# Cross attention in a decoder layer: router logits computed with tokens on the rows, from another PSUM bank, behind the next turn's first scores

## The chip, the cores and the metric

The kernel runs on one core of a Trainium2 chip. A core has a matrix engine (TensorE, PE in the profile, with its weight loads listed apart as PEld), a vector engine (VectorE, DVE), a scalar engine (ScalarE, ACT), GpSimd (POOL) and a queue engine that issues DMAs (SyncE, SP). Each runs its own instruction stream; they meet at semaphores. The metric is the device time of one execution in microseconds, median of the runs.

## The reference

One pre-norm decoder layer on x of shape (16, 256, 512): self-attention, cross attention with a context, and a mixture of 8 experts with top-2 routing. The cross attention and the router, which the change touches, are:

```
theta_x = einsum('ld,bdt->btl', theta_w, input2) + theta_b     # input2 = context
phi_x   = einsum('ld,bdt->blt', phi_w, input1) + phi_b[:, None]
scores  = einsum('btl,bls->bts', theta_x, phi_x)
p       = softmax(scores, axis=-1)
g_x     = einsum('ld,bdt->btl', g_w, input1) + g_b
t_x     = einsum('bts,bsl->blt', p, g_x)
h       = relu((t_x - mu) * rsqrt(var + eps) * ln_gamma + ln_beta)
w_t     = einsum('ol,blt->bot', out_w, h) + out_b[None, :, None]
x       = x + w_t + input2
xr      = layernorm(x)
probs   = softmax(xr @ Wg, axis=-1)                            # Wg: 512 x 8, the router logits are xr @ Wg
```

The arithmetic is float32. The kernel makes each product with three matmuls: an operand is split into a rounded part (hi) and the rest (lo), and hi·hi, hi·lo and lo·hi are added up in PSUM (`split_passes`, lines 100 to 104, which is why the matmuls carry the lines 102, 103 and 104).

## The kernel before, in words

The stages follow one another: constants, qkv projection, self-attention, cross attention, routing, experts. The change lies in `stage_cross` (line 843). It walks the 16 batches in 8 turns of two; the two batches of a turn are called chains (c = 0 and 1). Each chain has four PSUM banks of 128 x 512, `bank[c][0..3]`. Each engine's program is written by hand as front, middle and tail, and `turns` (line 898) strings them: front(0), then a hardware loop over middle(j), tail(j, True) for j = 0 to 6, then middle(7) and tail(7, False). The tail of turn j also does the front of turn j + 1, interleaved (`ahead`).

In the middle, PE makes the four 128 x 512 tiles of the scores of a chain (banks 3, 0, 1, 2 in this order, `SCORE_BANK`), DVE takes the row maximum of each (line 1088), ACT the exponential (1009), DVE divides by the sum (1094, 1096), PE transposes the probabilities (1252), ACT and DVE split them into hi and lo (1015, 1110), PE multiplies by g. DVE's own order is: the four maxima of chain 0; then for each tile the maximum of chain 1 followed by the normalisation of chain 0; then the normalisations of chain 1. PE's transposes wait until all four tiles of a chain are normalised.

In the tail come the layer norm over the whole tile, the output projection, the residual, and the norm of the rows (1179). PE transposes the normed rows of each chain into banks 0 and 1 (1286), ACT makes the hi part (1039) and DVE the lo part (1187) of this turned x3. DVE makes the lo part of theta of the next turn (1069) just before line 1187.

Then the router logits. The two parts of the 512 x 8 router weights are the stationary operand (8 columns), and the turned x3 of 256 tokens moves through: 4 x 3 = 12 matmuls of 256 columns per chain into 8 rows of bank 0. ACT copies the 8 x 256 result to SBUF (1043), PE transposes it in two pieces of 8 x 128 into bank 1 (1301), so that tokens lie on the rows, and DVE copies 128 x 16 logits out (1192). The scores of the next turn for a chain may not write banks 0 to 2 before both copies of that chain are done (waits at lines 1241 and 1242).

Of the kernel before, what the change touches and what calls it, by code (L numbers as in the profile page):

```python
# [19 lines left out]
P = 128  # L20
B, S, D = 16, 256, 512
NT = B * S // P
TPB = S // P
# [25 lines left out]
def wait_apart(eng, sem, value, passed, start=ONE):  # L49

    if not (isinstance(value, int) and value <= 0):
        eng.wait_ge(sem, start + value).then_inc(passed, 1)
# [790 lines left out]
def stage_cross(nc, io, t):  # L843
# [10 lines left out]
    with Scope(nc) as s:  # L854
# [6 lines left out]
        R2 = [s.sb(f"cx_r2_{c}", [P, 6, D], F32R) for c in range(CB)]  # L861
        R3 = [s.sb(f"cx_r3_{c}", [P, 4, D], F32R) for c in range(CB)]
        prob = [s.sb(f"cx_prob{c}", [P, NTT, D]) for c in range(CB)]
        lgT = [s.sb(f"cx_lgT{c}", [E, TPB, P]) for c in range(CB)]
        bank = [[s.ps(f"cx_bank{c}_{i}", [P, 512]) for i in range(4)] for c in range(CB)]
        st6 = s.sb("cx_st6", [P, CB, TPB, 6])
        mv = s.sb("cx_mv", [P, CB, TPB, 2])
# [13 lines left out]
        ctx_loaded = [s.sem(f"ctx_loaded{c}") for c in range(CB)]  # L881
        stored = [s.sem(f"cx_stored{c}") for c in range(CB)]
        names = ("xin", "ctx_hi", "ctx_lo", "ctx_res", "xin_hi", "xin_lo", "theta", "phi", "g", "theta_hi", "theta_lo",
                 "phi_hi", "phi_lo", "g_hi", "g_lo", "scores", "neg_max", "exp", "rinv", "norm", "turned",
                 "pT_hi", "pT_lo", "tx", "tx_kept", "row_stats", "row_moments", "row_sq", "row_m2", "all_moments",
                 "gmv", "gsq", "gvar", "gve", "grstd", "centred", "scaled", "h_hi", "h_lo", "out", "x2", "stats",
                 "moments", "eps", "rstd", "xn3", "x3T", "x3_hi", "x3_lo", "lgT", "lgT_kept", "logits",
                 "logits_kept", "passed_dve", "passed_pe", "passed_pool")
        sm = {n: s.sem("cx_" + n) for n in names}
        s.credit()  # L890
        block = s.ctx.enter_context(nc.Block())
        steps = B // CB
# [5 lines left out]
        def turns(eng, front, middle, tail):  # L898

            front(0)  # L900
            with eng.Fori(0, steps - 1) as j:
                middle(j)
                tail(j, True)
            middle(steps - 1)
            tail(steps - 1, False)

        @block.sync
        def _(sp):
# [62 lines left out]
        def _(act):  # L971
# [45 lines left out]
            def tail(j, ahead):  # L1017
                for c in chains:
                    n = CB * j + c
                    act.wait_ge(sm["tx"], ONE + n + 1)  # L1020
                    act.activation(prob[c][:, 0, :], bank[c][0][:], ACT.Identity, bias=t["g_b"][:])\
                        .then_inc(sm["tx_kept"], 1)
                    if ahead:
                        xin_hi(j + 1, c)
                if ahead:
                    ctx_hi(j + 1)
                    latent_hi(j + 1, "phi")
                for c in chains:
                    n = CB * j + c
                    act.wait_ge(sm["scaled"], ONE + n + 1)  # L1030
                    act.activation(R3[c][:, 0, :], prob[c][:, 2, :], ACT.Relu).then_inc(sm["h_hi"], 1)
                if ahead:
                    latent_hi(j + 1, "g")
                    latent_hi(j + 1, "theta")
                for c in chains:
                    n = CB * j + c
                    for u in range(TPB):
                        act.wait_ge(sm["x3T"], ONE + TPB * n + u + 1)
                        act.activation(R3[c][:, u, :], bank[c][u][:], ACT.Copy).then_inc(sm["x3_hi"], 1)
                for c in chains:  # L1040
                    n = CB * j + c
                    act.wait_ge(sm["lgT"], ONE + n + 1)
                    act.activation(lgT[c][:], bank[c][0][0:E, 0:TPB * P].rearrange("e (u n) -> e u n", u=TPB),
                                   ACT.Copy).then_inc(sm["lgT_kept"], 1)

            turns(act, front, middle, tail)

# [1 line left out]
        def _(dve):  # L1049
# [26 lines left out]
            def front(j):  # L1076
# [4 lines left out]
                for name in ("phi", "g", "theta"):  # L1081
                    latent_lo(j, name)

            def middle(j):
                def maximum(c, i):
                    n = CB * j + c
                    dve.wait_ge(sm["scores"], ONE + NTT * n + i + 1)
                    dve.tensor_reduce(nmx[:, c, i:i + 1], bank[c][SCORE_BANK[i]][:], AX.X, ALU.max, negate=True)\
                        .then_inc(sm["neg_max"], 1)

                def normalise(c, i):
                    n = CB * j + c
                    dve.wait_ge(sm["exp"], ONE + NTT * n + i + 1)
                    dve.reciprocal(rinv[:, c, i:i + 1], rsum[:, c, i:i + 1]).then_inc(sm["rinv"], 1)
                    dve.wait_ge(sm["rinv"], ONE + NTT * n + i + 1)
                    dve.tensor_scalar(prob[c][:, i, :], prob[c][:, i, :], rinv[:, c, i:i + 1], None, ALU.mult)\
                        .then_inc(sm["norm"], 1)

                for i in range(NTT):
                    maximum(0, i)  # L1100
                for c in chains:
                    for i in range(NTT):
                        if c + 1 < CB:
                            maximum(c + 1, i)
                        normalise(c, i)
                for c in chains:
                    n = CB * j + c
                    for i in range(NTT):
                        dve.wait_ge(sm["pT_hi"], ONE + NTT * n + i + 1)
                        dve.tensor_tensor(R1[c][:, NTT + i, :], bank[c][i][:], f32(R1[c][:, i, :]), ALU.subtract)\  # L1110
                            .then_inc(sm["pT_lo"], 1)

            def tail(j, ahead):
# [69 lines left out]
                for c in chains:  # L1183
                    n = CB * j + c
                    for u in range(TPB):
                        dve.wait_ge(sm["x3_hi"], ONE + TPB * n + u + 1)
                        dve.tensor_tensor(R3[c][:, 2 + u, :], bank[c][u][:], f32(R3[c][:, u, :]),
                                          ALU.subtract).then_inc(sm["x3_lo"], 1)
                for c in chains:
                    n = CB * j + c  # L1190
                    wait_apart(dve, sm["logits"], n + 1, sm["passed_dve"])
                    dve.tensor_copy(t["logits"][:, bass.ds(TPB * n, TPB), :],
                                    bank[c][1][:, 0:TPB * E].rearrange("p (u e) -> p u e", u=TPB))\
                        .then_inc(sm["logits_kept"], 1)

            turns(dve, front, middle, tail)

        @block.tensor
        def _(pe):
# [29 lines left out]
            def front(j):  # L1229
                phi(j)  # L1230
                g(j)
                theta(j)

            def middle(j):
                for c in chains:
                    n = CB * j + c
                    pe.wait_ge(sm["theta_lo"], ONE + n + 1)
                    pe.wait_ge(sm["phi_lo"], ONE + n + 1)
                    for i in range(NTT):
                        if i == 1:  # L1240
                            wait(pe, sm["lgT_kept"], n + 1 - CB)
                            wait(pe, sm["logits_kept"], n + 1 - CB)
                        m = split_passes(pe, bank[c][SCORE_BANK[i]][:],
                                         (R2[c][:, 0, i * P:(i + 1) * P], R2[c][:, 1, i * P:(i + 1) * P]),
                                         (R2[c][:, 2, :], R2[c][:, 3, :]))
                        m.then_inc(sm["scores"], 1)
                for c in chains:
                    n = CB * j + c
                    for i in range(NTT):
# [14 lines left out]
            def tail(j, ahead):  # L1264
# [16 lines left out]
                for c in chains:  # L1281
                    n = CB * j + c
                    for u in range(TPB):
                        pe.wait_ge(sm["xn3"], ONE + TPB * n + u + 1)
                        for k in range(KD):
                            m = pe.transpose(bank[c][u][:, k * P:(k + 1) * P], prob[c][:, u, k * P:(k + 1) * P],
                                             t["ident"][:])
                        m.then_inc(sm["x3T"], 1)
                for c in chains:
                    n = CB * j + c  # L1290
                    pe.wait_ge(sm["x3_lo"], ONE + TPB * (n + 1))
                    for k in range(KD):
                        m = split_passes(pe, bank[c][0][0:E, 0:TPB * P].rearrange("e (u n) -> e u n", u=TPB),
                                         [w[:, k, :] for w in t["router_w"]],
                                         [R3[c][:, q:q + TPB, k * P:(k + 1) * P] for q in (0, 2)], k == 0, k == KD - 1)
                    m.then_inc(sm["lgT"], 1)
                for c in chains:
                    n = CB * j + c
                    wait_apart(pe, sm["lgT_kept"], n + 1, sm["passed_pe"])
                    for u in range(TPB):  # L1300
                        m = pe.transpose(bank[c][1][:, u * E:(u + 1) * E], lgT[c][:, u, :], t["ident"][0:E, 0:E])
                    m.then_inc(sm["logits"], 1)

            turns(pe, front, middle, tail)
# [538 lines left out]
```

## Time and profile before

| | us |
|---|---|
| median of 3 runs | 3100.88 (3097.79 to 3101.97) |
| the profiled execution | 3099.93 |
| its span in the trace | 3098.2 |
| cross attention, scores of turn 0 to the end of turn 7 | 744.93 to about 1134.3 |

The profiled execution took 1.7 us more than the span of its trace, and it is 0.95 us below the median. Times in the rows are microseconds from the start of the span unless they are called ns. A row of a timeline has start, length, engine, line, operation, output and inputs, the count of merged instructions and, in brackets, the idle time of the engine before it with what ended it. PEclk is the granted clock of TensorE as a share of 2.4 GHz; at 0.50 it is the lower level, 1.2 GHz.

### The profile page before, as it was taken

How to read it: one execution, taken by the hardware profiler on the slowest of the kernel's cores; microseconds unless marked ns; L12 is line 12 of the kernel's file. 1: busy time of each engine (PE TensorE's matmuls, PEld its weight loads, DVE VectorE, ACT ScalarE, POOL GpSimd, SP SyncE). 2: the span in 40 equal slices, each digit the busy share in tenths (PEclk: the TensorE clock that was granted, in tenths of full speed). 3: DMA queues.
4: the chain of work that ended last, by engine and by line, in shares of the span. 5: the costliest groups of instructions: out<-in, count | busy, mean ns of one | idle time of the engine just before them, and what ended most of it. 6: DMA issues, size and time to landing. Idle time of an engine off the chain costs nothing.

```text
span 3098.2 us, 46522 instructions
## 1 busy us (share of the span) xinstructions
PE 2804.7 (91%) x16538; PEld 2355.9 (76%) x16538; DVE 1327.8 (43%) x2273; ACT 887.2 (29%) x1637; POOL 846.1 (27%) x1123
## 2 busy tenths in 40 slices
PE   6989999997787740799999999999999999999998
PEld 6855555476676630699999999999999999999997
DVE  6756777577888862113213213223223223223111
ACT  1126666623444422112112112112112112112110
POOL 4546777512222317201111110110210210210110
PEclk9999999998988965799999999999999999999999
DMA  3102222341212114203203213212112212122110
GB/s 103 41 2 39 46 46 46 60 112 46 81 42 80 61 39 106 66 20 105 79 25 109 73 45 95 66 58 88 60 59 85 64 65 86 55 72 82 37 48 20
DMA packets 97119, 194.60 MB, mean 63 GB/s; under 512 B 22126, under 2 KB 23822, under 8 KB 96848
## 3 DMA queue, kind: packets, MB, share of 16 engines
q1 hardware_dynamic: 75168, 131.85, 14.8%
q0 software_dynamic: 21808, 60.65, 6.3%
q8 instruction: 113, 1.85, 0.2%
q14 instruction: 30, 0.25, 0.0%
HBM read 148.77 MB, written 38.94 MB: 61 GB/s over the span
## 4 chain that ended last, share of the span: by engine, by line
PE 59%; issue 2%; DMA 1%; DVE 0%; POOL 0%; ACT 0%; SPq 0%; DVEq 0%; POOLq 0%
PE ex_hid L1709 29%; PE ex_acc L102 9%; PE ex_acc L103 9%; PE ex_acc L104 9%; PE ex_xb L1679 1%; DMA ex_raw<-in_w_tiles_dram 1%; DVE ex_w_l L1611 0%; ACT ex_w_h L1580 0%; DVE ex_w_l L1614 0%; DMA ex_ys<-xn_dram,ex_rows_in 0%; POOL out_dram L1561 0%; SPq L1507 0%; DMA ex_ys<-slot_table_dram 0%; ACT ex_w_h L1582 0%; DVE ex_ys L1622 0%
## 5 line engine op out<-in xcount | busy, mean ns | idle before, releaser
L1630 DVE SCALAR_TENSOR_TENSOR ex_h0l<-ex_hid,ex_h0h 128x640 fp32r<-128x640 f32 x128 | 105.6, 825 | 690.5 <-ACT ex_h0h L1589 683.2
L1630 DVE SCALAR_TENSOR_TENSOR ex_h1l<-ex_hid,ex_h1h 128x640 fp32r<-128x640 f32 x128 | 105.6, 825 | 613.8 <-ACT ex_h1h L1589 562.6
L1589 ACT ACTIVATE ex_h0h<-ex_hid 128x640 fp32r<-128x640 f32 x128 | 90.3, 706 | 739.0 <-PE ex_hid L1709 726.5
L1589 ACT ACTIVATE ex_h1h<-ex_hid 128x640 fp32r<-128x640 f32 x128 | 90.3, 706 | 737.7 <-PE ex_hid L1709 705.4
L652 DVE TENSOR_REDUCE at_nb<-at_ring 128x2 f32<-128x512 f32 (+1 forms) x384 | 246.9, 686 | 121.7 <-PE at_ring L758 121.7
L1525 POOL COPY ex_gi<-ex_slot_gather 128x1 int32 (+1 forms) x84 | 16.4, 196 | 904.9 <-PE ex_xb L1679 896.7
L102 PE MATMUL ex_acc<-ex_w_h,ex_h1h 128*128 128x512 f32 x640 | 254.8, 398 | 0.0
L102 PE MATMUL ex_acc<-ex_w_h,ex_h0h 128*128 128x512 f32 x640 | 253.4, 396 | 0.0
L103 PE MATMUL ex_acc<-ex_w_l,ex_h0h 128*128 128x512 f32 x640 | 250.3, 391 | 0.0
L103 PE MATMUL ex_acc<-ex_w_l,ex_h1h 128*128 128x512 f32 x640 | 250.2, 391 | 0.0
L104 PE MATMUL ex_acc<-ex_w_h,ex_h1l 128*128 128x512 f32 x640 | 249.8, 390 | 0.0
L104 PE MATMUL ex_acc<-ex_w_h,ex_h0l 128*128 128x512 f32 x640 | 249.5, 390 | 0.0
L590 ACT ACTIVATE at_pT<-at_st 128x512 f32<-128x512 f32 x384 | 210.4, 609 | 128.0 <-PE at_st L768 127.8
L1709 PE MATMUL ex_hid<-ex_xT0h,ex_w_h 128*128 128x320 f32 x1024 | 234.6, 310 | 3.2 <-issue 1.7
L1709 PE MATMUL ex_hid<-ex_xT0l,ex_w_h 128*128 128x320 f32 x1024 | 234.3, 310 | 0.0
L1709 PE MATMUL ex_hid<-ex_xT0h,ex_w_l 128*128 128x320 f32 x1024 | 234.2, 310 | 0.0
L1709 PE MATMUL ex_hid<-ex_xT1h,ex_w_l 128*128 128x320 f32 x1024 | 233.4, 309 | 0.0
L1709 PE MATMUL ex_hid<-ex_xT1l,ex_w_h 128*128 128x320 f32 x1024 | 233.3, 309 | 0.0
L1709 PE MATMUL ex_hid<-ex_xT1h,ex_w_h 128*128 128x320 f32 x1024 | 232.7, 308 | 0.0
L1561 POOL DMA_INDIRECT out_dram<-ex_ys,ex_rows_out x80 | 89.5, 1118 | 519.3 <-DVE ex_ys L1622 504.4
L1709 PEld LDWEIGHTS ex_hid<-ex_xT0h,ex_w_h 128*128 128x128 f32 x1024 | 176.9, 189 | 14.9 <-issue 3.6
L1709 PEld LDWEIGHTS ex_hid<-ex_xT1h,ex_w_h 128*128 128x128 f32 x1024 | 176.4, 188 | 10.0
(271 smaller groups left out, 5980.0 us busy)
## 6 DMA issues: line engine op xcount, KB each, us to landing
ex_raw<-in_w_tiles_dram SPq DMA_DIRECT2D x256, 256.0 KB
x_in<-in_x_dram SPq DMA_DIRECT2D x32, 256.0 KB
act<-at_raw SPq DMA_DIRECT2D x128, 64.0 KB
at_recb<-o_rec_dram SPq DMA_DIRECT2D x16, 512.0 KB
k<-in_x_dram SPq DMA_DIRECT2D x32, 256.0 KB, 2.7
cx_ctx<-in_ctx_dram SPq DMA_DIRECT2D x16, 512.0 KB
out_dram<-cx_res SPq DMA_DIRECT2D x16, 512.0 KB
xn_dram<-cx_prob SPq DMA_DIRECT2D x16, 512.0 KB
```

The source lines that it names most:

```text
L102: eng.matmul(out, lhs[0], rhs[0], start=first, stop=False, **kw)
L103: eng.matmul(out, lhs[0], rhs[1], start=False, stop=False, **kw)
L104: return eng.matmul(out, lhs[1], rhs[0], start=False, stop=last, **kw)
L590: act.activation(pT[slot][:], st[n % 3][:], ACT.Exp).then_inc(sm["probs"], 1)
L652: dve.tensor_reduce(nb[e][:, r, p % 2, heads, qb], bank(e, f"s{n}")[:].rearrange("p (h k) -> p h k", h=heads.stop - heads.start), AX.X, AL ...
L1525: pool.tensor_copy(gi[r][:], slot_gather[:, bass.ds(n, 1)]).then_inc(sm["idx_col"], 1)
L1561: pool.indirect_dma_start(io["out_rows"][:, :], bass.IndirectOffsetOnAxis(rows_out[:, i:i + 1], 0), ys[:, i, :], None, bounds_check=B * S ...
L1589: act.activation(h[f % 2][0][:], hid[:, :, 0:HB], ACT.Relu).then_inc(sm["h_hi"], 1)
L1630: dve.scalar_tensor_tensor(h[f % 2][1][:], hid[:, :, 0:HB], 0.0, f32(h[f % 2][0][:]), ALU.max, ALU.subtract).then_inc(sm["h_lo"], 1)
L1679: q = pe.transpose(bank[:, k * P:(k + 1) * P], source[:, k * P:(k + 1) * P], t["ident"][:])
L1709: i = pe.matmul(hid[:, z, 0:HB], w1[a][:, f, k, :], xT[b][q][:, k, z * HB:(z + 1) * HB], start=k == 0 and a + q == 0, stop=k == KD - 1 and ...
```

## The change

The logits are computed the other way round: the turned x3 of 128 tokens is the stationary operand (128 columns) and the router weights move (8 columns). The result has tokens on the rows at once, so ACT's copy and PE's small transposes go, with the buffer and two of the semaphore steps. Per chain it is 2 x 4 x 3 = 24 matmuls. They write bank 2 instead of banks 0 and 1. The first of the four score tiles of both chains of the next turn (bank 3) is issued ahead of them, in the tail; `middle` makes tiles 1 to 3 only. DVE's copy of the logits moves from the end of the tail into the next middle, between the third and the fourth maximum of chain 0 (after the last turn it stands alone), and PE waits for that copy before the fourth score tile of a chain, which writes bank 2. The loop's first pair, middle(0) and tail(0, True), is written out ahead of the loop.

```diff
         def turns(eng, front, middle, tail):
             front(0)
-            with eng.Fori(0, steps - 1) as j:
+            middle(0)
+            tail(0, True)
+            with eng.Fori(1, steps - 1) as j:
                 middle(j)
                 tail(j, True)
...
-                for c in chains:
-                    n = CB * j + c
-                    act.wait_ge(sm["lgT"], ONE + n + 1)
-                    act.activation(lgT[c][:], bank[c][0][0:E, 0:TPB * P].rearrange("e (u n) -> e u n", u=TPB),
-                                   ACT.Copy).then_inc(sm["lgT_kept"], 1)
...
+            def keep_logits(j):
+                for c in chains:
+                    n = CB * j + c
+                    wait_apart(dve, sm["logits"], n + 1, sm["passed_dve"])
+                    dve.tensor_copy(t["logits"][:, bass.ds(TPB * n, TPB), :],
+                                    bank[c][2][:, 0:TPB * E].rearrange("p (u e) -> p u e", u=TPB))\
+                        .then_inc(sm["logits_kept"], 1)
...
                 for i in range(NTT):
+                    if i == NTT - 1 and has_group(j):
+                        keep_logits(j - 1)
                     maximum(0, i)
...
-                for c in chains:
-                    n = CB * j + c
-                    wait_apart(dve, sm["logits"], n + 1, sm["passed_dve"])
-                    dve.tensor_copy(t["logits"][:, bass.ds(TPB * n, TPB), :],
-                                    bank[c][1][:, 0:TPB * E].rearrange("p (u e) -> p u e", u=TPB))\
-                        .then_inc(sm["logits_kept"], 1)
...
                 theta(j)
+                scores(j, 0)
-            def middle(j):
+            def scores(j, *some):
                 for c in chains:
                     n = CB * j + c
                     pe.wait_ge(sm["theta_lo"], ONE + n + 1)
                     pe.wait_ge(sm["phi_lo"], ONE + n + 1)
-                    for i in range(NTT):
-                        if i == 1:
-                            wait(pe, sm["lgT_kept"], n + 1 - CB)
+                    for i in some:
+                        if i == NTT - 1:
                             wait(pe, sm["logits_kept"], n + 1 - CB)
                         m = split_passes(pe, bank[c][SCORE_BANK[i]][:], ...)
-                        m.then_inc(sm["scores"], 1)
+                        m.then_inc(scored[i > 0], 1)
+            def middle(j):
+                scores(j, *range(1, NTT))
...
+                if ahead:
+                    scores(j + 1, 0)
                 for c in chains:
                     n = CB * j + c
                     pe.wait_ge(sm["x3_lo"], ONE + TPB * (n + 1))
-                    for k in range(KD):
-                        m = split_passes(pe, bank[c][0][0:E, 0:TPB * P].rearrange("e (u n) -> e u n", u=TPB),
-                                         [w[:, k, :] for w in t["router_w"]],
-                                         [R3[c][:, q:q + TPB, k * P:(k + 1) * P] for q in (0, 2)], k == 0, k == KD - 1)
-                    m.then_inc(sm["lgT"], 1)
-                for c in chains:
-                    n = CB * j + c
-                    wait_apart(pe, sm["lgT_kept"], n + 1, sm["passed_pe"])
                     for u in range(TPB):
-                        m = pe.transpose(bank[c][1][:, u * E:(u + 1) * E], lgT[c][:, u, :], t["ident"][0:E, 0:E])
+                        for k in range(KD):
+                            m = split_passes(pe, bank[c][2][:, u * E:(u + 1) * E],
+                                             [R3[c][:, q + u, k * P:(k + 1) * P] for q in (0, 2)],
+                                             [w[:, k, :] for w in t["router_w"]], k == 0, k == KD - 1)
                     m.then_inc(sm["logits"], 1)
```

## Rows read from the trace of the kernel before

**Rows 1.** Page, busy us of each engine, share of the span, instructions.
```profile
PE 2804.7 (91%) x16538; PEld 2355.9 (76%) x16538; DVE 1327.8 (43%) x2273; ACT 887.2 (29%) x1637; POOL 846.1 (27%) x1123
```

**Rows 2.** Stretches, turns 1 and 2: length, busy of PE, PEld, DVE, ACT, POOL, clock.
```profile
794.90:842.86 47.96, 37.80 (x213) 31.50 (x213) 42.61 (x87) 23.32 (x44) 14.17 (x12) 0.93 0.16 61
842.86:893.84 50.98, 40.38 (x212) 33.47 (x213) 43.02 (x87) 23.85 (x44) 14.13 (x12) 0.87 0.19 66
```

**Rows 3.** Waits of DVE, 744.93 to 1134.3: us in total, times, longest.
```profile
DVE logits L1192 <- PE cx_bank L1301: 27.9, 16, 3.9
DVE cx_nmx L1088 <- PE cx_bank L104: 6.2, 7, 0.9
```

**Rows 4.** Timeline of PE, end of turn 4 (lower clock).
```profile
984.11 1.97 PE L1286 MATMUL cx_bank<-ident,cx_prob 128*128 128x128 f32 x8 [0.48 <-DVE cx_prob L1179]
987.08 0.38 PE L102 MATMUL cx_bank<-cx_r,router_w_hi 128*8 128x256 f32 x1 [1.00 <-DVE cx_r L1187]
...
991.38 0.28 PE L104 MATMUL cx_bank<-cx_r,router_w_lo 128*8 128x256 f32 x1
...
992.83 0.47 PE L102 MATMUL cx_bank<-cx_r 128*128 128x512 f32 x1 [0.36 <-issue]
```

**Rows 5.** Timeline of PE, end of turn 1 (full clock).
```profile
838.75 0.28 PE L102 MATMUL cx_bank<-cx_r,router_w_hi 128*8 128x256 f32 x1 [1.86 <-DVE cx_r L1187]
...
841.41 0.28 PE L104 MATMUL cx_bank<-cx_r,router_w_lo 128*8 128x256 f32 x1
...
842.86 0.47 PE L102 MATMUL cx_bank<-cx_r 128*128 128x512 f32 x1 [0.36 <-issue]
```

**Rows 6.** Timeline of DVE, end of turn 4.
```profile
984.43 1.40 DVE L1069 SCALAR_TENSOR_TENSOR cx_r<-cx_bank,theta_b_col,cx_r 128x512 fp32r<-128x512 f32 x2
985.75 2.48 DVE L1187 TENSOR_TENSOR cx_r<-cx_bank,cx_r 128x512 fp32r<-128x512 f32 x4
992.14 0.17 DVE L1192 COPY logits<-cx_bank 128x16 f32 x1 [3.92 <-PE cx_bank L1301]
...
993.80 2.76 DVE L1088 TENSOR_REDUCE cx_nmx<-cx_bank 128x1 f32<-128x512 f32 x4 [0.91 <-PE cx_bank L104]
```

**Rows 7.** Timeline of DVE, end of turn 1.
```profile
837.42 2.48 DVE L1187 TENSOR_TENSOR cx_r<-cx_bank,cx_r 128x512 fp32r<-128x512 f32 x4
...
843.82 3.43 DVE L1088 TENSOR_REDUCE cx_nmx<-cx_bank 128x1 f32<-128x512 f32 x5 [0.91 <-PE cx_bank L104]
```

**Rows 8.** Stretches, end of turn 4, columns as in rows 2.
```profile
984.00:987.00 3.00, 1.97 (x8) 1.57 (x8) 3.00 (x7) 1.49 (x3) 1.00 (x1) 0.50 0.87 330
987.00:990.60 3.60, 3.52 (x17) 2.18 (x18) 1.22 (x3) 0.37 (x1) 3.60 (x2) 0.50 0.22 27
990.70:992.80 2.10, 1.44 (x12) 0.90 (x10) 0.26 (x2) 0.37 (x1) 0.00 (x0) 1.00 0.71 217
```

**Rows 9.** Timelines of the weight loads (PEld), five places.
```profile
967.93 0.19 PEld L103 LDWEIGHTS cx_bank<-g_w_lo,cx_r 128*128 128x128 f32 x1
968.04 0.19 PEld L104 LDWEIGHTS cx_bank<-g_w_hi,cx_r 128*128 128x128 f32 x1
...
991.15 0.09 PEld L103 LDWEIGHTS cx_bank<-cx_r,router_w_hi 128*8 128x8 f32 x1
...
964.82 0.30 PEld L1268 LDWEIGHTS cx_bank<-cx_pmv,avg 128*128 128x128 f32 x2 [2.19 <-DVE cx_pmv L1127]
...
400.66 0.42 PEld L755 LDWEIGHTS at_ring<-at_ks,at_qs 48*128 48x128 f32 x4
...
950.45 6.43 PEld L1252 LDWEIGHTS cx_bank<-ident,cx_prob 128*128 128x128 f32 x32 [3.33 <-DVE cx_prob L1096]
```

**Rows 10.** Timeline of DVE, end of turn 7.
```profile
1130.66 0.69 DVE L1187 TENSOR_TENSOR cx_r<-cx_bank,cx_r 128x512 fp32r<-128x512 f32 x1 [0.16 <-ACT cx_r L1039]
...
1134.05 0.17 DVE L1192 COPY logits<-cx_bank 128x16 f32<-128x16 f32 x1 [0.42 <-PE cx_bank L1301]
```

**Rows 11.** Timeline of DVE, start of turn 0.
```profile
745.79 0.75 DVE L1069 SCALAR_TENSOR_TENSOR cx_r<-cx_bank,theta_b_col,cx_r 128x512 fp32r<-128x512 f32 x1 [0.92 <-ACT cx_r L991]
```

More of the change, by code:

```diff
@@ L863, in stage_cross @@
         prob = [s.sb(f"cx_prob{c}", [P, NTT, D]) for c in range(CB)]
-        lgT = [s.sb(f"cx_lgT{c}", [E, TPB, P]) for c in range(CB)]
         bank = [[s.ps(f"cx_bank{c}_{i}", [P, 512]) for i in range(4)] for c in range(CB)]
@@ L883, in stage_cross @@
         names = ("xin", "ctx_hi", "ctx_lo", "ctx_res", "xin_hi", "xin_lo", "theta", "phi", "g", "theta_hi", "theta_lo",
-                 "phi_hi", "phi_lo", "g_hi", "g_lo", "scores", "neg_max", "exp", "rinv", "norm", "turned",
+                 "phi_hi", "phi_lo", "g_hi", "g_lo", "first_scores", "scores", "neg_max", "exp", "rinv", "norm", "turned",
                  "pT_hi", "pT_lo", "tx", "tx_kept", "row_stats", "row_moments", "row_sq", "row_m2", "all_moments",
                  "gmv", "gsq", "gvar", "gve", "grstd", "centred", "scaled", "h_hi", "h_lo", "out", "x2", "stats",
-                 "moments", "eps", "rstd", "xn3", "x3T", "x3_hi", "x3_lo", "lgT", "lgT_kept", "logits",
+                 "moments", "eps", "rstd", "xn3", "x3T", "x3_hi", "x3_lo", "logits",
                  "logits_kept", "passed_dve", "passed_pe", "passed_pool")
         sm = {n: s.sem("cx_" + n) for n in names}
+        scored = (sm["first_scores"], sm["scores"])
         s.credit()
@@ L905, in turns, with has_group @@
             tail(steps - 1, False)
+        def has_group(j):
+            return not isinstance(j, int) or j > 0
         @block.sync
@@ L1086, in maximum @@
                     n = CB * j + c
-                    dve.wait_ge(sm["scores"], ONE + NTT * n + i + 1)
+                    dve.wait_ge(scored[i > 0], ONE + ((NTT - 1) * n + i if i else n + 1))
                     dve.tensor_reduce(nmx[:, c, i:i + 1], bank[c][SCORE_BANK[i]][:], AX.X, ALU.max, negate=True)\
@@ L1188, in tail @@
                                           ALU.subtract).then_inc(sm["x3_lo"], 1)
-                for c in chains:
-                    n = CB * j + c
-                    wait_apart(dve, sm["logits"], n + 1, sm["passed_dve"])
-                    dve.tensor_copy(t["logits"][:, bass.ds(TPB * n, TPB), :],
-                                    bank[c][1][:, 0:TPB * E].rearrange("p (u e) -> p u e", u=TPB))\
-                        .then_inc(sm["logits_kept"], 1)
             turns(dve, front, middle, tail)
+            keep_logits(steps - 1)
         @block.tensor
```

## The prediction, made before the change was run

> **What bounds the kernel now.** I read the page first, then the cross attention by turns, then the waits of DVE in it, then the timelines of PE and DVE around the router logits. Over the whole span PE is busy 91% [rows 1], but this average is made by the experts and the self-attention; the change touches only some 390 of 3098 us. In these, DVE has the most work: 42.6 to 43.0 us of a turn of 48.0 to 51.0 us [rows 2]. So DVE's order of work sets the turn, and what can be gained or lost is DVE's idle time. Most of it lies in one place: DVE waits 27.9 us in total for the small transposes of the logits, and 6.2 us right behind that for the first scores of the next turn [rows 3]. There PE is on the path, and DVE and ACT have nothing else.
>
> I measure that place from X, the start of the first x3 lo part (line 1187) of a turn. There are 7 such places between two turns. They come in two kinds, with the clock. At the end of turn 4 the array runs at 1.2 GHz from 984 to 990.6 and at 2.4 GHz behind it [rows 8]; the chain from X = 985.75 is: first router matmul at X + 1.33, 24 of them until X + 5.63, copy and transposes of both chains, first score matmul at X + 7.08 [rows 4], first maximum at X + 8.05 [rows 6]. At the end of turn 1 all is at full clock: router from X + 1.33 to X + 3.99, first score at X + 5.44 [rows 5], first maximum at X + 6.40 [rows 7]. The turns alternate, so four of the seven places are of the first kind (H) and three of the second (F); one long and one short turn stand in rows 2. Four maxima take 2.76 us, one 0.69 [rows 6]. So the first maximum of chain 1, from which on DVE works without a gap, starts at X + 10.8 (H) and X + 9.15 (F). I compare this point.
>
> **The change part by part.**
>
> Router matmuls. Away go 24 matmuls of 256 columns per turn. They cost 4.3 us in H and (841.41 - 838.75) = 2.66 us for 23 steps, 0.116 us each, in F. In come 2 x 24 = 48 matmuls of 8 moving columns, each with its own weight load of 128 columns. The trace has no such matmul. Nearest rows: the g projection, also with fresh 128-column loads of this data type, starts its loads 0.11 us apart, and a load record of 128 columns is 0.19 us long where one of 8 columns is 0.09 us, so 120 columns cost 0.10 us [rows 9]. The pair of line 1268, with 128-column loads and only 2 moving columns, has its loads (0.30 - 0.19) = 0.11 us apart [rows 9]. Both say that the load sets the pace, not the moving side. From below, loads of 48 rows in the self-attention stand (0.42 - 0.19) / 3 = 0.077 us apart; from above, 32 loads at the lower clock took 6.43 us, (6.43 - 0.23) / 31 = 0.20 us each [rows 9]. I take 0.111: 48 x 0.111 = 5.33 us, with the ends 3.7 and 9.6 us.
>
> First scores ahead. 6 matmuls of 512 columns, issued when PE would wait for x3 lo. Chain 1's theta lo part is ready at about X + 0.1 [rows 6]. At full clock, where a score matmul follows the other by 0.227 us (three in 0.68 us), they end by X + 1.4, just as the x3 lo parts of chain 0 are ready (X + 1.33): hidden. At the lower clock the transposes end at X + 0.1 (984.11 + 1.97, less the drain of the last) [rows 4] and the scores take twice as long, until X + 2.7, and the router starts 1.35 us later. What hides them is the idle time of 1.00 to 1.86 us in front of the router [rows 4, 5].
>
> Copy and transposes of the logits. Behind the last router matmul lie now 1.45 us (991.38 to 992.83, 841.41 to 842.86) until the first score [rows 4, 5]. 0.36 us of it is issue at the loop's end [rows 4] and stays, as do 0.28 us of the last matmul. So 0.8 us go, and with them ACT's copy, which lies in this chain.
>
> Path at full clock: X + 1.33, + 47 x 0.111 = X + 6.55 the last router matmul, + 0.64 = X + 7.2 the first matmul of score tile 1, + 0.96 (as from 992.83 to 993.80 [rows 4, 6]) = X + 8.15 the maximum of tile 1. The maximum of tile 0 was done meanwhile, which saves 0.69 us of DVE.
>
> Copy of the logits between the maxima. It is a new wait on the path. PE may not write tile 3 of chain 0 before DVE has copied the logits out of bank 2. DVE copies behind the maximum of tile 2, which ends at X + 9.52; + 0.17 for the copy [rows 6], + 0.15 for the register work and semaphore ahead and behind it (my estimate from the 0.1 us between DVE's end and PE's start at other places) = X + 9.85 the first matmul of tile 3, + 0.96 = X + 10.8 its maximum, + 0.69 = X + 11.5 the first maximum of chain 1. In between DVE makes the second copy and stands idle some 0.8 us. Before, PE had all four tiles ready without this turn-around. Behind the waiting score matmul in PE's queue are the tiles of chain 1; at 0.68 us each they stay ahead of DVE, which takes 1.2 us per maximum and normalisation.
>
> So F goes from 9.15 to 11.5, + 2.35 us; H goes from 10.8 to 11.5, + 0.7 us, or + 2.05 us if the scores ahead run at the lower clock. Sum over the places: 3 x 2.35 + 4 x (0.7 to 2.05) = 9.9 to 15.3 us.
>
> Ends of the stage. In turn 0 PE now makes tile 0 of chain 1 between the tiles 0 and 1 of chain 0, and waits for its theta lo part, which ends at 746.54 [rows 11]. Tile 1 of chain 0 starts 0.1 + 0.68 us behind that, at 747.3, and its maximum at 748.25, where it was about 747.15: + 1.1 us. In turn 7 nothing runs ahead; x3 lo of chain 1 is ready at 1131.35 and chain 0's routing starts at 1129.70, as now: + 5.33 + 0.5 = 1135.5 for the end of the copies, where it was 1134.2 [rows 10]: + 1.3 us.
>
> Unrolled turn. One more body of code for each engine and one loop end (0.36 us) less: 0 to 1 us for fetching; I take nothing. Exponential of tile 0 earlier: nothing waits for it. No DMA changes its place in the SP queue. The bytes moved are the same.
>
> A word on the clock ahead of the router. The 32 transposes from 950.45 run at half the rate throughout [rows 9]. The Trainium skill, "TensorE: Matmul & The Clock Gate", Part 4 (PE-mode transpose), says that transposes don't engage the full clock. By that rule the scores ahead would always find a low clock behind the transposes of x3, and the sum would be at its upper end. In this trace the three F places keep the full clock through the same transposes.
>
> Total: 9.9 to 15.3, + 1.1, + 1.3 = 12.3 to 17.7 us, middle 15. The span becomes 3098.2 + 15 = 3113, the profiled execution 3099.9 + 15 = 3114.9; on the median, which stands 0.95 us above it, 3116.
>
> **The rivals.**
>
> (B) The clock falls during the small matmuls. They move 8 columns each 0.111 us, 3 ns of streaming at 2.4 GHz; if such work doesn't hold the clock, a part of the router and the scores behind it run at 1.2 GHz. For it: in H the clock is down after PE's idle time with only 8 transposes [rows 4, 8], and at the top end each load takes 0.20 us [rows 9]. Against: PE is never without an instruction, and in H 256-column matmuls using only 8 columns of the array brought the clock back [rows 8]. Price per place: a quarter of the router at the lower clock, 12 x 0.1 = 1.4 us, and three score tiles of chain 0 (0.6 us more for the first, and 1.4 us more until the fourth maximum), 2 us: 3.4 x 7 = 24 us, so 3140; 3160 if the whole router falls.
>
> (C) The other side: the load doesn't bind. If a weight load were hidden fully and only the moving columns counted, 8 columns would cost, by (0.227 - 0.116) / 256 = 0.43 ns a column, about 0.02 us a matmul. The router then ends with x3 lo of chain 1 (X + 2.5) + 24 x 0.02 = X + 3.0, tile 1 follows at X + 3.6, the first maximum of chain 1 at X + 7.9: H - 2.9, F - 1.25, sum - 15.3; with + 1.1 and - 1.8 at the ends - 16 us, 3085. It decides from a spacing of about 0.072 us downwards (15 us / (8 x 48) = 0.039 us below 0.111). Against it stand both 0.11 us rows; for it only the 0.077 us of the 48-row loads, and this is nearly the break-even. The same page of the Trainium skill, section "Back-to-back issue gap", gives about 60 cycles for matmuls of up to 64 columns; by that rule 48 of them are an estimated 1.2 us, and it is this rival.
>
> (D) Near nothing: the loads overlap in part (0.077 to 0.085 us, which takes 10 to 13 us off), or the turns' new phase leaves the full clock in more places than now (an H turn is 3.0 us longer than an F turn [rows 2], of which 1.65 us lie in the place itself, so 1.35 us elsewhere; four of these are 5 us). Time about 3104.
>
> **How the numbers follow.** Likeliest forecast (A, 3116, own range 3109 to 3121): 0.45. B 0.28, C 0.12, D 0.15. 0.2% is 6.2 us, about what a measurement of this kernel can tell from no change. Slower by more: A 0.42, B 0.28, D 0.03, that is 0.73. Faster by more: C 0.11, D 0.02, that is 0.13. Within: 0.14. The range 3100 to 3142 leaves out C and the upper part of B, 0.18 in all.
>
> **What would show it.** The spacing of the 128-column loads in the router: 0.11 us (A), 0.2 us in part (B), under 0.07 us (C). The granted clock from the router to the scores: 1.00 (A), 0.50 (B). The first maximum of chain 1 at X + 11.5. A gap of 0.8 us on DVE between the copy and the fourth maximum, released by PE, and one of 1.3 us (X + 8.56 to X + 9.85) on PE ahead of tile 3, released by the copy. Turns of about 50 to 53 us. I am wrong in the mechanism if the turns get shorter, or if DVE has no gap there.

## The result, and the profile after

The changed kernel takes 3137.02 us (median of 4, 3130.99 to 3140.83), the kernel before 3099.34 us beside it; the ratio is 1.0123, with a 95% interval of 1.0105 to 1.0141. It is 37.7 us slower. The forecast was 3116 with an effect of 15 us; the measured effect is two and a half times that. The time is near the one that rival B gave (3140).

The page of the kernel after, answering to [rows 1], with the granted clock in the 40 slices of the span (tenths of 2.4 GHz):

```profile
PE 2863.4 (91%) x16698; PEld 2417.7 (77%) x16698; DVE 1324.9 (42%) x2273; ACT 883.1 (28%) x1621; POOL 836.9 (27%) x1123
...
PEclk9989999998787775699999999999999999999999
```

DVE has no more work than before (1324.9 against 1327.8 us); PE has 58.7 us more, in 160 instructions more. Instructions don't explain most of this: the 48 narrow matmuls of a turn (8 moving columns) would add 2.7 us a turn at 0.111 us each, some 21 us in 8 turns. The clock does, as the stretches show (length, busy of PE, PEld, DVE, ACT and POOL, clock; first a whole turn, then three parts of the place between two turns):

```profile
910.90:965.70 54.80, 47.49 (x234) 40.92 (x233) 42.36 (x86) 23.34 (x42) 14.12 (x12) 0.78 0.16 57
956.50:959.00 2.50, 2.50 (x23) 2.44 (x22) 1.49 (x3) 0.78 (x2) 2.50 (x2) 1.00 0.19 11
959.00:966.00 7.00, 7.00 (x32) 6.81 (x32) 0.00 (x0) 0.00 (x0) 0.87 (x1) 0.51 0.41 146
966.00:972.70 6.70, 5.84 (x14) 4.06 (x14) 4.11 (x10) 3.06 (x9) 0.00 (x0) 0.50 0.00 0
```

A turn takes 54.8 us, where it took 48.0 and 51.0 in turn, and its mean clock is 0.78, where it was 0.93 and 0.87 [rows 2]. The fall happens in the middle of the router matmuls, while PE shows no gap at all (7.00 of 7.00 us busy). PE's timeline, the same place:

```profile
956.75 0.17 PE L102 MATMUL cx_bank<-router_w_hi,cx_r 128*128 128x8 f32 x1
956.78 0.25 PE L103 MATMUL cx_bank<-router_w_lo,cx_r 128*128 128x8 f32 x1
956.89 0.25 PE L104 MATMUL cx_bank<-router_w_hi,cx_r 128*128 128x8 f32 x1
...
959.12 0.36 PE L103 MATMUL cx_bank<-router_w_lo,cx_r 128*128 128x8 f32 x1
959.34 0.36 PE L104 MATMUL cx_bank<-router_w_hi,cx_r 128*128 128x8 f32 x1
959.55 0.35 PE L102 MATMUL cx_bank<-router_w_hi,cx_r 128*128 128x8 f32 x1
...
964.46 0.35 PE L104 MATMUL cx_bank<-router_w_hi,cx_r 128*128 128x8 f32 x1
964.67 0.77 PE L102 MATMUL cx_bank<-cx_r 128*128 128x512 f32 x1
...
968.44 0.80 PE L102 MATMUL cx_bank<-cx_r 128*128 128x512 f32 x1 [0.86 <-DVE logits L1089]
```

The first router matmuls are 0.11 us apart, from 959.12 on they are 0.213 us apart, and the score matmuls behind them take 0.43 us each instead of 0.23. The router takes 7.9 us (956.75 to 964.67), where it took 2.7 or 4.3 us. What DVE sees of it, against [rows 6, 7]; X is 954.92:

```profile
954.92 2.47 DVE L1198 TENSOR_TENSOR cx_r<-cx_bank,cx_r 128x512 fp32r<-128x512 f32 x4
957.31 0.68 DVE L1097 TENSOR_REDUCE cx_nmx<-cx_bank 128x1 f32<-128x512 f32 x1
966.34 0.69 DVE L1097 TENSOR_REDUCE cx_nmx<-cx_bank 128x1 f32<-128x512 f32 x1 [8.35 <-PE cx_bank L104]
967.62 0.69 DVE L1097 TENSOR_REDUCE cx_nmx<-cx_bank 128x1 f32<-128x512 f32 x1 [0.59 <-PE cx_bank L104]
968.23 0.30 DVE L1089 COPY logits<-cx_bank 128x16 f32 x2
970.13 1.29 DVE L1097 TENSOR_REDUCE cx_nmx<-cx_bank 128x1 f32<-128x512 f32 x2 [1.60 <-PE cx_bank L104]
```

The maximum of tile 1 starts at X + 11.4, the fourth at X + 15.2, and the first maximum of chain 1 at X + 15.8, where it was X + 9.15 or X + 10.8. DVE's waits in the stage, which were 27.9 and 6.2 us [rows 3]:

```profile
DVE cx_nmx L1097 <- PE cx_bank L104: 72.0, 22, 8.4
DVE logits L1089 <- PE cx_bank L104: 6.1, 2, 4.5
```

34 us of waiting became 78. Measured from the first phi matmul to the last copy of logits, the cross attention takes 443.4 us (732.1 to 1175.5), where it took 402.6 (731.6 to 1134.2): 40.8 us more, and the span has 40.2 more. So nothing outside the stage matters. Of the 40.8, 35.3 lie between the X of turn 0 and that of turn 7 (375.6 against 340.4), 2.2 ahead of them, and 3.35 behind X of turn 7.

### The profile page after: what moved, and what is told of

It reads as the page before. It is cut to its first block, busy times and chain, and to the rows that moved or that the text cites. A ratio compares the mean times of both kernels' runs of the same rounds, so it can differ in the third digit from the quotient of the medians.

```text
span 3138.4 us, 46758 instructions
## 1 busy us (share of the span) xinstructions
PE 2863.4 (91%) x16698; PEld 2417.7 (77%) x16698; DVE 1324.9 (42%) x2273; ACT 883.1 (28%) x1621; POOL 836.9 (27%) x1123
## 4 chain that ended last, share of the span: by engine, by line
PE 58%; POOL 2%; issue 1%; DMA 0%; DVE 0%; ACT 0%; DVEq 0%; POOLq 0%
PE ex_hid L1716 29%; PE ex_acc L103 9%; PE ex_acc L102 9%; PE ex_acc L104 9%; POOL slot_table_dram L1539 2%; PE ex_xb L1686 1%; POOL out_dram L1568 0%; DMA ex_ys<-xn_dram,ex_rows_in 0%; DMA ex_ys<-slot_table_dram 0%; DMA slot_table_dram<-choice,choice_slot 0%; POOL ex_xg L1534 0%; POOL ex_ys L1549 0%; PE ex_acc L1686 0%; DVE ex_h0l L1637 0%; DVE ex_ys L1629 0%
## 5 line engine op out<-in xcount | busy, mean ns | idle before, releaser
L1568 POOL DMA_INDIRECT out_dram<-ex_ys,ex_rows_out x80 | 83.2, 1040 | 520.0 <-DVE ex_ys L1629 505.1
```

Of the source, the lines that this page charges most:

```text
L1568: pool.indirect_dma_start(io["out_rows"][:, :], bass.IndirectOffsetOnAxis(rows_out[:, i:i + 1], 0), ys[:, i, :], None, bounds_check=B * S ...
```

## The experiments

Three theories stood. N: the low clock comes from matmuls that move only 8 columns (narrow ones, in what follows). O: it comes from the new order (scores ahead, PE waiting for the copy). C: what costs is the copy of the logits between the maxima. The stage lengths below run from the first phi matmul to the start of the last copy of the logits in the profiled execution; by this measure the kernel before has 402.4 us and the changed one 443.2. This is of use because the start of the stage moves by up to 7 us between profiles (729.9 to 737.2).

**e1_wide.** The router matmuls move 128 columns (the same 8 columns 16 times over), with the same 48 loads; DVE's copy picks the first 8 of each 128 results.

```diff
-                            m = split_passes(pe, bank[c][2][:, u * E:(u + 1) * E],
+                            m = split_passes(pe, bank[c][2][:, u * P:(u + 1) * P].rearrange("p (r e) -> p r e", e=E),
                                              [R3[c][:, q + u, k * P:(k + 1) * P] for q in (0, 2)],
-                                             [w[:, k, :] for w in t["router_w"]], k == 0, k == KD - 1)
+                                             [w[:, k, :].unsqueeze(1).to_broadcast([P, P // E, E])
+                                              for w in t["router_w"]], k == 0, k == KD - 1)
```

> The changed kernel, with the router matmuls moving 128 columns in place of 8 (the same 8 weight columns 16 times over, by an access pattern of stride 0, into 128 columns of bank 2; the logits are the first 8). Same 48 weight loads, order and waits. Theory N (the low clock comes from matmuls that move only 8 columns): clock 1.00 through the router and the scores behind it, loads 0.11 us apart, router 5.3 us, gap of the fourth maximum about 0.9 instead of 1.6 us, time about 3114 (my first forecast, 15 us over before). Theory O (it comes from the new order, the scores ahead and the wait for the copy): no change, about 3137. Theory C (the copy between the maxima is what costs): no change, about 3137.

Measured: 3117.93 us (5 runs, 3114.52 to 3119.63), ratio to before 1.0059 (1.0045 to 1.0073), stage 423.6 us. The stretches of the router and of the scores behind it, then DVE at the same place, X = 943.56:

```profile
944.90:950.30 5.40, 5.40 (x48) 5.27 (x47) 1.74 (x3) 0.78 (x2) 3.62 (x2) 1.00 0.42 109
950.30:955.00 4.70, 3.84 (x20) 2.93 (x20) 2.38 (x6) 1.53 (x5) 0.00 (x0) 1.00 0.27 98
```

```profile
945.96 0.68 DVE L1097 TENSOR_REDUCE cx_nmx<-cx_bank 128x1 f32<-128x512 f32 x1
951.69 1.39 DVE L1097 TENSOR_REDUCE cx_nmx<-cx_bank 128x1 f32<-128x512 f32 x2 [5.05 <-PE cx_bank L104]
953.00 0.30 DVE L1089 COPY logits<-cx_bank 128x16 f32 x2
954.22 1.29 DVE L1097 TENSOR_REDUCE cx_nmx<-cx_bank 128x1 f32<-128x512 f32 x2 [0.93 <-PE cx_bank L104]
```

Sixteen times the moving columns, on the same loads, and the kernel is 19 us faster. The clock is 1.00 from the router to the last score tile, here and in the other six places between turns. This settles N against O and C for half of the loss: neither the order nor the waits differ here. It also shows the kernel on which the forecast was built: tile 1's maximum at X + 8.13 (forecast 8.15), the fourth at X + 10.66 (10.8), DVE's gap 0.93 us (0.8), PE's wait for the copy 0.86 us.

Behind the last turn the picture is another. The 48 matmuls of that router, with 128 moving columns too, follow each other without a gap from 1143.25 to 1153.34, each 0.213 us after the one before, at a clock of 0.50 from end to end:

```profile
1148.79 0.17 DVE L1089 COPY logits<-cx_bank 128x16 f32<-128x16 f32 x1 [3.88 <-PE cx_bank L104]
1153.90 0.17 DVE L1089 COPY logits<-cx_bank 128x16 f32<-128x16 f32 x1 [4.94 <-PE cx_bank L104]
```

There the clock was at 0.50 when the router began. So 128 columns kept a full clock in seven places, but did not bring a low one back in this one.

**e2_copy1.** The copy between the first and the second maximum.

```diff
-                    if i == NTT - 1 and has_group(j):
+                    if i == 1 and has_group(j):
                         keep_logits(j - 1)
```

> The changed kernel, with the copy of the logits between the first and the second maximum of chain 0 instead of the third and the fourth: DVE stands idle there anyway, and PE finds the copy done when it comes to the fourth tile. Theory N: the clock falls as before (0.50 from mid router), the gap of 1.6 us on DVE goes but PE's half-speed score tiles (1.28 us each against 0.69 per maximum) still hold DVE, so 1.0 to 1.3 us a turn: about 3129. Theory C: most of the 38 us goes, about 3105. Theory O: between, 3120 to 3130, if the clock stays up once PE does not wait.

Measured: 3137.45 us (4 runs, 3135.57 to 3140.87), ratio 1.0128 (1.0112 to 1.0143): no difference from the changed kernel, a miss for all three. DVE at X = 1007.16:

```profile
1017.34 0.17 DVE L1089 COPY logits<-cx_bank 128x16 f32 x1 [4.95 <-PE cx_bank L104]
1018.58 0.69 DVE L1097 TENSOR_REDUCE cx_nmx<-cx_bank 128x1 f32<-128x512 f32 x1 [1.07 <-PE cx_bank L104]
1019.86 0.69 DVE L1097 TENSOR_REDUCE cx_nmx<-cx_bank 128x1 f32<-128x512 f32 x1 [0.59 <-PE cx_bank L104]
1021.14 1.29 DVE L1097 TENSOR_REDUCE cx_nmx<-cx_bank 128x1 f32<-128x512 f32 x2 [0.59 <-PE cx_bank L104]
```

The edit does its work: the fourth maximum starts at X + 13.98 instead of X + 15.2, and each maximum now waits 0.59 us for a score tile at the lower clock. But this turn is 54.6 us long, against 54.8; 1.0 us of the 1.2 is lost again in the rest of the turn. Only the first three turns of the profile are shorter (53.2, 50.8 and 53.5 us from X to X). The stage is 6 us shorter there (437.0), and in the medians nothing is left. Why the rest of a turn lengthens I did not settle. C is refuted as the cause of the part that N explains; what the copy costs at full clock is seen in e5_wide_copy1.

**e3_noahead.** All four score tiles behind the router again.

```diff
             def front(j):
                 theta(j)
-                scores(j, 0)
...
             def middle(j):
-                scores(j, *range(1, NTT))
+                scores(j, *range(NTT))
...
-                if ahead:
-                    scores(j + 1, 0)
```

> The changed kernel, with the first score tiles not issued ahead of the router matmuls: all four tiles of a chain follow the router, as before the change. Theory N: the clock falls all the same; one more half-speed tile on the path (1.3 us) and its maximum, less 0.1 us in front of the router: 3137 + 7 x 1 = about 3144. Theory O: the clock stays up, router 5.3 us, about 3118 or less.

Measured: 3161.45 us (5 runs, 3158.88 to 3167.00), ratio 1.0203 (1.0189 to 1.0217), stage 465.8 us. The stretch of its router:

```profile
970.20:980.40 10.20, 10.20 (x45) 9.82 (x46) 0.25 (x1) 0.00 (x0) 1.61 (x1) 0.50 0.35 103
```

The direction is N's, the size is not: +24 us against the changed kernel where I expected +7. PE now comes to the router with a low clock, and in none of the seven places between turns do the narrow matmuls bring it back: all 48 run at 0.213 us, 10.3 us. The 256-column matmuls of the kernel before started at the same low level and had the full clock back within 3.6 us [rows 8]. In the changed kernel the scores ahead begin at the low clock too, and the clock rises while they run (from 0.57 us to 0.23 us a matmul):

```profile
954.90 0.78 PE L102 MATMUL cx_bank<-cx_r 128*128 128x512 f32 x1
955.47 0.51 PE L103 MATMUL cx_bank<-cx_r 128*128 128x512 f32 x1
955.82 0.39 PE L104 MATMUL cx_bank<-cx_r 128*128 128x512 f32 x1
956.05 0.40 PE L102 MATMUL cx_bank<-cx_r 128*128 128x512 f32 x1
```

So the scores ahead are the good part of the change: with them the router starts at full clock.

**e4_aheadonly.** The scores ahead and the written-out turn, with the old router, its copies and banks.

> The scores ahead alone: the changed kernel with the old router (24 matmuls of 256 columns, 8-column weights, banks 0 and 1), ACT's copy, the small transposes and DVE's copy at the end of the tail. Theory N: no narrow stream, so the clock is as in the kernel before; each turn saves the first maximum (0.69 us) on DVE where the scores ahead are hidden: about 3099 - 4 = 3095, between 3090 and 3103. Theory O: the clock falls more often than before, 3110 or more.

Measured: 3086.03 us (5 runs, 3085.13 to 3092.07), ratio 0.9965 (0.9951 to 0.9979), stage 392.6 us: faster than before by 12.6 us. PE at one place (X = 883.38):

```profile
885.11 0.28 PE L102 MATMUL cx_bank<-cx_r,router_w_hi 128*8 128x256 f32 x1
887.77 0.28 PE L104 MATMUL cx_bank<-cx_r,router_w_lo 128*8 128x256 f32 x1
...
889.33 0.47 PE L102 MATMUL cx_bank<-cx_r 128*128 128x512 f32 x1 [0.47 <-DVE logits L1095]
```

With the scores ahead the router takes 2.66 us here, as in the F places of before, and in all seven places the first copy of the logits comes at X + 5.0 to X + 5.2, so none has the long router of an H place (X + 6.4 there, X + 4.8 in F). This is more than the 4 us that I gave for the earlier maximum, and the time lies below the range that I expected.

**e5_wide_copy1.** The edits of e1 and e2 together.

> The changed kernel with both edits: 128 moving columns in the router matmuls, and the copy of the logits between the first and the second maximum. Against the wide one alone (3118) only the wait of the fourth score tile for the copy is gone. If that wait costs what the wide one shows (a gap of 0.93 us on DVE per turn), 7 x 0.93 = 6.5 us less: 3111. If the turn's clock takes it back (as with 8 columns, where the same edit moved nothing), 3116 to 3118.

Measured: 3102.26 us (11 runs, 3099.76 to 3106.93), ratio 1.0018 (1.0009 to 1.0027), stage 406.1 us. DVE at X = 939.79:

```profile
944.30 0.17 DVE L1089 COPY logits<-cx_bank 128x16 f32 x1 [1.44 <-PE cx_bank L104]
946.98 0.17 DVE L1089 COPY logits<-cx_bank 128x16 f32 x1 [2.50 <-PE cx_bank L104]
947.48 2.67 DVE L1097 TENSOR_REDUCE cx_nmx<-cx_bank 128x1 f32<-128x512 f32 x4 [0.33 <-PE cx_bank L104]
```

There the copies lie in DVE's idle time, and the other three maxima of chain 0 and the first of chain 1 run without a gap. This edit, which brought nothing with 8 columns, brings 14 us with 128, more than the 6.5 us expected (5.2 us over the kernel before beside it, where e1_wide is 19.3 over its own). In the profiles the stage is 17.5 us shorter. Some 8.5 us of it are in the places (the first maximum of chain 1 at X + 10.0 on the mean instead of X + 11.25). Another 4.5 us lie behind X of the last turn (7.8 us to the end of the last copy instead of 12.3): there the clock comes back during the first matmuls of the router, and the wait for the second copy is 2.50 us instead of 4.94. So a part of the gain is the clock's and not that of the wait. The other 4.5 us are spread over the stage, and I have no proof of their cause.

**e6_peel.** The kernel before, with its first turn written out ahead of the loop and nothing else.

> The kernel before, with only the first turn of the cross attention written out ahead of the loop. My sum: nothing, 3099, within 2 us. Rival: the longer code costs fetches on every engine, 3102 or more.

Measured: 3093.85 us (11 runs, 3089.95 to 3100.79) beside 3097.05 us of before, ratio 0.9991 (0.9982 to 1.0000), stage 399.7 us. The unrolled turn doesn't cost; it may bring 3 us, at the edge of what can be told.

**e7_late and e8_late_wide.** The router behind all score tiles of both chains, into bank 3, with 8 and with 128 moving columns. The core of the edit, which both share:

```diff
-    SCORE_BANK = (3, 0, 1, 2)
+    SCORE_BANK = (3, 2, 0, 1)
...
             def middle(j):
-                scores(j, *range(1, NTT))
+                scores(j, *range(NTT))
+                if has_group(j):
+                    router(j - 1, True)
```

> The changed kernel with the router matmuls (8 moving columns) moved behind all four score tiles of both chains, into bank 3 behind the exponential of tile 0; nothing issued ahead; the score tiles use the banks in the order 3, 2, 0, 1; the copy of the logits stands ahead of the last normalisation. PE stands idle there in the kernel before, 2.9 us a turn. DVE's maxima then follow x3 lo without a gap: 4 to 5.5 us a turn less than before. Theory N: the narrow matmuls drop the clock, the router takes up to 9 us where there is room for 4.6, and the transposes behind it are late: 3085 to 3105. If the narrow stream cost nothing in this place (PE idle there would drop the clock anyway), 3070.

> As the late router, but moving 128 columns in place of 8. Theory N: clock 1.00 through the router, 5.3 us against 4.6 us of room, the transposes 1 us late: 3099 - 7 x 4.7 + 7 x 1 + 2 = about 3075, and clearly faster than the late one with 8 columns. Rival: the columns don't matter there, both alike.

Measured: 3081.76 us (5 runs, 3076.11 to 3082.95), ratio 0.9945 (0.9932 to 0.9959) with 8 columns; 3069.65 us (5 runs, 3067.87 to 3076.38), ratio 0.9910 (0.9897 to 0.9924) with 128. Both beat both kernels, and both lie below what I expected (3085 to 3105 for theory N with 8 columns, about 3075 with 128). With 8 columns, two turns as stretches, and from PE's timeline the transposes behind the router in the first of them:

```profile
926.65:972.20 45.55, 41.33 (x233) 36.81 (x232) 42.43 (x88) 22.68 (x43) 14.20 (x12) 0.87 0.19 69
972.20:1018.76 46.56, 40.58 (x236) 36.34 (x234) 42.74 (x87) 23.11 (x43) 14.20 (x12) 0.90 0.19 68
```

```profile
938.10 5.38 PE L1278 MATMUL cx_bank<-ident,cx_prob 128*128 128x128 f32 x32
```

With 128 columns, the same two views, and DVE's maxima:

```profile
927.86:972.23 44.37, 38.18 (x235) 33.39 (x233) 41.99 (x87) 22.42 (x43) 14.19 (x12) 0.96 0.20 71
```

```profile
939.45 3.69 PE L1279 MATMUL cx_bank<-ident,cx_prob 128*128 128x128 f32 x32
```

```profile
927.86 2.47 DVE L1198 TENSOR_TENSOR cx_r<-cx_bank,cx_r 128x512 fp32r<-128x512 f32 x4
930.25 3.07 DVE L1097 TENSOR_REDUCE cx_nmx<-cx_bank 128x1 f32<-128x512 f32 x5
```

With 128 columns all maxima of chain 0 and the first of chain 1 follow x3 lo (X = 927.86) without a gap, and a turn of 44.4 us holds 42.0 us of DVE work: the wait is gone. It is gone with 8 columns too (X + 2.39 for the first maximum in both). Between the turns the router itself runs at 0.11 us a matmul in both, but for its first four or five matmuls in every second turn with 8 columns, and takes at most 5.7 us, not the 9 that I allowed for. The price of the 8 columns falls on what stands behind: 32 transposes take 5.38 us, in every second turn 6.4 to 6.5, where they take 3.69, and the whole kernel 12 us more. Behind the last turn the router runs at 0.213 us a matmul in both.

## Why the prediction was wrong, point by point

**The bound.** Right: DVE's work sets the turn (1324.9 us after, 1327.8 before), and what changed is its idle time at the one place, 34 us before and 78 after.

**The step that failed** is the path at full clock: I took 48 x 0.111 = 5.33 us for the router and full speed for the scores behind it, and put the fall of the clock aside as rival B, at 0.28, with the argument that PE is never without an instruction. It never is, and the clock falls all the same. In the place shown 21 matmuls ran at 0.111 us (956.78 to 959.12) and the other 26 at 0.213 us: 7.9 us instead of 5.33. In the six places of this kind 22 to 27 of the 48 ran at the lower clock. The score tiles behind them ran at half rate, so DVE waited 1.60 us for the fourth one instead of 0.8. The first maximum of chain 1 came at X + 15.8, not X + 11.5: 4.3 us too little in each of six places. e1_wide, where only the moving columns differ, puts it at X + 11.25. In the seventh place the whole router ran at full clock and only the scores behind it at the lower one.

**B's own price** was 3.4 us a place, with a quarter of the router at the lower clock (its 12 x 0.1 is 1.2 us and not 1.4). It was about half of the router, 4.3 us in six places, and none of it and 1.3 us in the seventh (X + 12.8). In sum B stood at 39 us over before, and the stage shows 40.8: B had the mechanism, and the nearness of the sum owes something to the seventh place, which made up for a part of the other six.

**The load sets the pace.** Right: 0.111 us from one matmul to the next with 8 and with 128 moving columns, as from [rows 9]. Rival C is refuted: behind the first pair of a router (956.75 and 956.78) no spacing below 0.11 us was seen. The figure of about 60 cycles that I took beside it from the Trainium skill, "TensorE: Matmul & The Clock Gate", section "Back-to-back issue gap", is one for the isolated gap between matmuls. I was wrong to apply it to matmuls that each bring a load of 128 columns: 48 of them took 5.2 us at full clock (e1_wide), more than four times my estimate. The upper end of 0.20 us, which I kept for the range only, is near what about half of them ran at (0.213).

**The copy as a new wait.** Right in its place and nearly in its size: 0.86 us on PE and 0.93 us on DVE at full clock (e1_wide) against 1.3 and 0.8. Taking it away brought 14 us with 128 columns (e5_wide_copy1), a part of which is the clock behind the last turn, and nothing measurable with 8 (e2_copy1).

**The scores ahead.** I took them as hidden, and in H turns as late by 1.35 us. They began at the low clock in six of the seven places (in the seventh it rose within the first of them), and the router started at X + 1.6 to X + 2.1, so 0.3 to 0.8 us late. I missed their main effect, which is on the clock: with them the router starts at 1.00 in the changed kernel, without them it runs at 0.50 to the end (e3_noahead, + 24 us), and with the old router they are a gain of 12.6 us (e4_aheadonly; up to 3 of them may come from the written-out turn).

**The ends.** Turn 0: + 2.2 us (forecast 1.1). The wait of tile 1 cost what I forecast: its maximum starts 3.36 us behind the first score matmul (746.24 to 749.60), where it was 2.22 us; the other 1.1 us I can't place. Turn 7: + 3.35 (1.3); the router of chain 1 ran at half rate there too. The written-out turn: nothing or a small gain, as taken.

**The sum.** 35.3 + 2.2 + 3.35 = 40.8 us in the stage against 15. At the seven places themselves, by the first maximum of chain 1, 37.2 us were lost; the rest of the turns gave 1.9 back. With 128 columns the kernel came out at 3118, 2 us from the forecast, and this nearness is in part luck. It ran 19.3 us over the kernel before beside it, which was itself 2.2 us below the median that I had started from. Its stage is 21.2 us over before (to the end of the last copy): 11.5 us between the X of turn 0 and that of turn 7, 8.2 of them at the places, for which I had 9.9 to 15.3; 3.5 us ahead of them, for which I had 1.1; and 6.3 us behind, for which I had 1.3, because the last router ran at the lower clock. So at full clock the path from X to X + 11.5 holds, and the terms of the ends were too small.

What stays open: why the copy's place moved nothing with 8 columns and 14 us with 128, and why the clock came back in the last router of e5_wide_copy1 and not in those of e1_wide and e8_late_wide. The turns differ in where the low stretches fall, and no run here isolates that.

## What to carry to other kernels

Before you swap the operands of a small matmul, count what each side brings: here 24 matmuls with 8-column loads and 256 moving columns became 48 with 128-column loads and 8 moving columns, which doubled the time at full clock and took the clock with it. Where narrow matmuls can't be avoided, try to widen the moving side with a repeated (stride 0) pattern as far as the load hides it. Here 128 columns in place of 8 left the spacing at 0.111 us and gave 19 us. It kept the clock up where it was up; where it was down, behind the last turn, it ran at half rate to the end, so look also at what stands ahead. And a chain of work that two engines wait for belongs where its engine is idle: the same router behind all score tiles made the kernel 27 us faster than it was.

## What the runs showed of the hardware

- The granted clock fell to 0.50 in the midst of gapless PE work that moved 8 columns per matmul, and stayed at 1.00 in the seven places between turns when the same loads moved 128 (e1_wide). The Trainium skill, "TensorE: Matmul & The Clock Gate", Part 1, puts the clock down to how busy the PE has been; the profile's busy share, 7.00 of 7.00 us at a clock of 0.51, shows that PE being busy by the profile is not enough.
- Matmuls that each bring a load of 128 columns didn't bring a low clock back either: 48 of them with 8 moving columns, 10.3 us, all at 0.50 (e3_noahead, seven places), and 48 with 128 moving columns, as long, all at 0.50 (e1_wide and e8_late_wide, behind the last turn). Matmuls of 256 columns with 8-column loads had it back within 3.6 us [rows 8]. In e5_wide_copy1 the clock rose during the first matmuls of such a router, so this isn't a rule.
- A load of 128 columns of the rounded float32 type paces matmuls at 0.111 us at 2.4 GHz and 0.213 us at 1.2 GHz. The same page of the Trainium skill, section "LDWEIGHTS (loading the stationary operand)", gives columns / 1.2, an estimated 107 ns for 128; the trace agrees at the full clock, and at the lower one the measured 0.213 us stands.
